# A mixer-and-experts layer on one core: another order and another split of the work before the first expert

### Which function is being tuned?

```python
u = ln(x) @ W_in                      # 64 -> 128 (x_ssm) + 16 (B) + 16 (C) + 8 (dt)
dA = softplus(dt + dt_bias) * -exp(A_log)
KV = einsum('bls,blhp->bhsp', B, V * dA[..., None])
y = einsum('bls,bhsp->blhp', C, KV) + V * D
x = x + (ln(y) * ln_gamma + ln_beta) @ W_out
t = ln(x)
w_dense = softmax over the two largest of (t @ Wg + bg), zero elsewhere
x = x + sum_e w_dense[:, e] * (gelu(t @ W1[e] + b1[e]) @ W2[e] + b2[e])
```

### What was edited?

Only `fill()` and what it calls are changed; `turn(g)` runs the same work from turn 1 on.

- `kv_of` for groups 0 to 2 multiplies v by b in fp32 (8 products) in place of three 16-bit products each (24). For these groups the low half of v (`v_lo`) and the split of b are not computed. `bd` has two buffers.
- In the fill the subtraction that makes the low half of u (`low_half`) goes from GpSimd to VectorE; in the turns it stays on GpSimd. The low half of w1 goes to VectorE, reading w1 unscaled, and ScalarE writes the high half in one pass (before: a scaling pass and a cast).
- On all engines group 0's chain (`kv_of`, `kg_of`, `rg_of`, `y_of`) stands ahead of group 1's projection, and group 1's inner output and group 3's transpose stand behind group 0's router. `add_bw` of groups 2 and 3 moves into turn 0.
- `finish_first_mix` reads group 0's output part from PSUM; the copy of it on ScalarE is left out.
- The loads of `w_vbd` are issued by SyncE, and the ScalarE table is loaded first.

```diff
@@ gpsimd
             def fill():
                 scales_in(0)
-                low_half(0)
                 scales_in(1)
-                low_half(1)
                 add_bw(0)
                 scales_in(2)
-                low_half(2)
-                low_w1(0)
+                inner_scales(0)
                 scales_in(3)
-                inner_scales(0)
-                low_half(3)
+                pool.wait_ge(S["x1_ready"], 1)
+                add_bw(1)
                 scales(0)
-                low_w1(1)
-                add_bw(1)
-                add_bw(2)
-                add_bw(3)
...
+                    if p in (3, 4) and g == 0:
+                        add_bw(p - 1)
@@ scalar
-            def scale_w1(part):
+            def high_w1(part):
...
-                act.activation(w1_2[:, cols], w1_2[:, cols], ACT.Copy, scale=WSCALE).then_inc(w1_scaled, 1)
-                act.wait_ge(w1_scaled, part + 1)
-                act.copy(w1_hi[:, cols], w1_2[:, cols]).then_inc(w1_high, 1)
+                act.activation(w1_hi[:, cols], w1_2[:, cols], ACT.Copy, scale=WSCALE).then_inc(w1_high, 1)
...
                     copy_vbd(0, part)
                 exp_a_log()
                 softplus(0)
+                prepare_weights()
                 copy_ut(1)
-                prepare_weights()
+                copy_rg_const()
+                copy_b1()
+                copy_bw()
+                high_w1(0)
+                copy_kvt(0)
+                copy_kg(0)
                 for part in range(3):
                     copy_vbd(1, part)
-                copy_rg_const()
-                copy_b1()
-                copy_kvt(0)
-                copy_kg(0)
-                softplus(1)
-                scale_w1(0)
-                scale_w1(1)
-                copy_ut(2)
                 for b in range(IMAGES):
                     squares(0, b)
-                for part in range(3):
-                    copy_vbd(2, part)
+                softplus(1)
+                copy_ut(2)
                 copy_kvt(1)
+                copy_vbd(2, 0)
                 copy_kg(1)
-                copy_ut(3)
+                copy_vbd(2, 1)
+                copy_vbd(2, 2)
+                high_w1(1)
+                flip_out(0)
                 softplus(2)
                 gelu_tables()
                 for b in range(IMAGES):
                     squares(1, b)
-                flip_out(0)
+                copy_ut(3)
                 tanh_of(0)
@@ tensor
+                        if g < FULL_K:
+                            ins = pe.matmul(kv_p(g)[:, 32 * b:32 * b + D_STATE], v[g % 2][:, cols],
+                                            bd[g % 2][:, t, 0:D_STATE], start=(t == 0), stop=True,
+                                            skip_group_check=True)
+                            continue
...
                     vbd_of(0, part)
                 prepare_weights()
                 transposes(1)
-                for part in range(3):
-                    vbd_of(1, part)
                 prepare_rg_const()
+                prepare_bw()
                 kv_of(0)
                 kg_of(0)
                 rg_of(0)
-                transposes(2)
+                for part in range(3):
+                    vbd_of(1, part)
                 for b in range(IMAGES):
                     y_of(0, b)
-                for part in range(3):
-                    vbd_of(2, part)
+                transposes(2)
                 kv_of(1)
+                vbd_of(2, 0)
                 kg_of(1)
+                vbd_of(2, 1)
+                vbd_of(2, 2)
                 rg_of(1)
-                transposes(3)
-                for b in range(IMAGES):
-                    y_of(1, b)
                 flip(0)
                 pe.wait_ge(w_split, 1)
                 logits_of(0)
-                pe.wait_ge(w_split_lo, 1)
+                for b in range(IMAGES):
+                    y_of(1, b)
+                transposes(3)
@@ vector
+            def low_half(g):
+
+                dve.wait_ge(S["us_hi"], g + 1)
+                dve.tensor_tensor(us[:, :, C:2 * C], u[:, :, :], us[:, :, 0:C], ALU.subtract).then_inc(S["us_ready"], 1)
+
+            def low_w1(part):
+
+                cols = slice(part * EXPERTS * HIDDEN // 2, (part + 1) * EXPERTS * HIDDEN // 2)
+                dve.wait_ge(w1_high, part + 1)
+                dve.scalar_tensor_tensor(out=w1_lo[:, cols], in0=w1_2[:, cols], scalar=WSCALE, in1=w1_hi[:, cols],
+                                         op0=ALU.mult, op1=ALU.subtract).then_inc(w_split_lo, 1)
...
                 centre_in(0)
                 stats_in(1)
                 scale_in(0)
+                low_half(0)
                 split_vbd()
+                prepare_weights()
                 centre_in(1)
                 scale_in(1)
-                prepare_weights()
+                low_half(1)
                 step_inputs(0)
-                split_b(0)
                 finish_weights()
                 steps(0)
                 scale_v(0)
                 stats_in(2)
                 centre_in(2)
-                step_inputs(1)
+                low_w1(0)
                 scale_in(2)
                 add_constant(0)
+                low_rg(0)
+                low_half(2)
+                step_inputs(1)
+                stats_in(3)
+                inner_variance(0)
                 steps(1)
-                stats_in(3)
-                split_b(1)
                 scale_v(1)
-                inner_variance(0)
-                centre_in(3)
-                scale_in(3)
-                split_router_weights()
-                step_inputs(2)
                 finish_first_mix()
                 ffn_stats(0)
+                ffn_centre(0)
                 add_constant(1)
-                ffn_norm(0)
+                centre_in(3)
+                ffn_scale(0)
                 ffn_split(0)
-                split_b(2)
+                low_rg(1)
+                step_inputs(2)
+                split_router_weights()
+                scale_in(3)
+                low_half(3)
+                top_two(0)
                 steps(2)
+                gate_weights(0)
                 scale_v(2)
-                top_two(0)
-                gate_weights(0)
+                low_w1(1)
```

More of the change, by code:

```diff
@@ L50, in sem @@
             return ctx.enter_context(nc.semaphore(name))
-        banks = [ctx.enter_context(nc.psum_tensor(f"bank{i}", [P, 1024], F32)) for i in range(4)]
+        psum = ctx.enter_context(nc.psum_tensor("bank", [P, 4096], F32))
+        banks = [psum[:, 1024 * i:1024 * i + 1024] for i in range(4)]
         def bank(i):
@@ L101, in build @@
         v_lo = sb("v_lo", [P, GT], F16)
-        bd = sb("bd", [P, TILES, BD])
+        bd = [sb(f"bd{i}", [P, TILES, BD]) for i in range(2)]
         b_hi = sb("b_hi", [P, TILES, D_STATE], F16)
@@ L212, in build @@
         PARTS = ((0, 3), (3, 6), (6, 8))
-        FILL_V, FILL_Y = 3, 2
+        FILL_V, FILL_Y, FULL_K = 3, 2, 3
         def vbd_p(g, part):
@@ L219, in vbd_p, with ut_p, kv_p, kg_p @@
             return to[:, 0:n * VBD].rearrange("p (t n) -> p t n", n=VBD)
+        def ut_p(g):
+            return (bank(2) if g == 2 else shared[1]).bitcast(F16)
         def yo_p(g, b):
             return bank(3 + b) if g < FILL_Y else shared[0]
-        kv_p, kg_p = shared[0][:, 0:P], shared[0][:, P:P + RG]
+        def kv_p(g):
+            return (shared[1] if g == 1 else shared[0])[:, 0:P]
+        def kg_p(g):
+            return (shared[1] if g == 1 else shared[0])[:, P:P + RG]
         rg_p = banks[3][:, :].rearrange("p (k n) -> p k n", k=2)[:, :, 0:IMAGES // 2 * RG]
-        ut_p, xt_p = shared[1].bitcast(F16), shared[1].bitcast(F16)
+        xt_p = shared[1].bitcast(F16)
         logits_p, wdt_p, sum_p = shared[1], shared[1], shared[1]
@@ L246, in has, with copied @@
             return 0 <= g < GROUPS
+        def copied(g, b):
+            return IMAGES * (g - 1) + b
         def added(g, e):
@@ L264, in build @@
         N_CONV, N_FFN = 16 * 7, 16 * 4
-        PREP_WC_PSUM, PREP_WVD_PSUM, PREP_MEAN, PREP_BW_PSUM, PREP_RGC, PREP_B1 = range(1, 7)
-        PREP_BW, PREP_WC, PREP_WVD, PREP_RGC_S, PREP_B1_S = range(1, 6)
+        PREP_WC_PSUM, PREP_WVD_PSUM, PREP_MEAN, PREP_RGC, PREP_B1, PREP_BW_PSUM = range(1, 7)
+        PREP_WC, PREP_WVD, PREP_RGC_S, PREP_B1_S, PREP_BW = range(1, 6)
         PREP_BETA, PREP_GW, PREP_WCPAD, PREP_WVD_D, PREP_J, PREP_W, PREP_NEGA = range(1, 8)
@@ L280, in _ @@
             load_x(1)
+            for rows in (slice(0, C), slice(C, P)):
+                sp.dma_start(w_vbd[rows, 0:D_INNER + D_STATE],
+                             W_in[:, 0:D_INNER + D_STATE]).then_inc(vbd_loaded, 16)
+                sp.dma_start(w_vbd[rows, D_INNER + D_STATE:VBD],
+                             W_in[:, D_INNER + 2 * D_STATE:]).then_inc(vbd_loaded, 16)
             sp.dma_start(b1_r[:, :], b1.rearrange("e (c p) -> (e c) p", p=P)).then_inc(b1_loaded, 16)
@@ L446, in _ @@
         def _(act):
```

(68 more changed lines are left out.)

36 lines of the change are left out of this document (13 added, 23 removed).

### Where does the old version spend its time?

The page is one execution under the profiler, slowest core; times in us unless marked ns, Lnnn a source line. Parts: engine busy times, 40 slices in busy tenths (PEclk is TensorE's granted clock), DMA queues, the critical chain, the costliest instruction groups (busy, mean ns, idle before and its releaser), DMA issues.

```text
span 320.6 us, 6295 instructions
## 1 busy us (share of the span) xinstructions
PE 281.7 (88%) x2116; PEld 119.3 (37%) x2116; DVE 234.0 (73%) x717; ACT 216.5 (68%) x424; POOL 163.3 (51%) x131
## 2 busy tenths in 40 slices
PE   0585644899999999999999999999999999899992
PEld 0464432533343434433343335342434223233330
DVE  4878999479959897898969896978676465921224
ACT  1358443897879877787879786976667666567550
POOL 5454573425784089706981498327812681432070
PEclk9999855899999999999999999999999999999998
DMA  4591000065163014501440126101710163127011
GB/s 119 121 213 27 1 0 2 5 125 138 28 171 74 0 39 122 139 4 40 114 132 20 35 81 154 34 19 52 182 51 7 50 176 72 33 67 188 13 35 33
DMA packets 48048, 23.37 MB, mean 73 GB/s; under 512 B 6912, under 2 KB 47504, under 8 KB 48016
## 3 DMA queue, kind: packets, MB, share of 16 engines
q1 hardware_dynamic: 46816, 22.84, 28.6%
q10 hardware_dynamic: 1200, 0.13, 0.3%
HBM read 20.59 MB, written 2.36 MB: 72 GB/s over the span
## 4 chain that ended last, share of the span: by engine, by line
PE 65%; ACT 9%; DVE 9%; issue 5%; DVEq 0%; ACTq 0%
PE bank L816 30%; PE bank L802 23%; ACT h L587 5%; PE bank L773 3%; PE bank L717 2%; ACT L519 2%; PE bank L789 2%; PE bank L829 1%; DVE hw L1177 1%; DVE wd L1180 1%; PE bank L736 1%; DVE xc L961 1%; PE bank L744 1%; PE bank L852 1%; ACT L523 1%
## 5 line engine op out<-in xcount | busy, mean ns | idle before, releaser
L587 ACT ACTIVATE h<-bank,b_c 128x1024 f32<-128x1024 f32 x128 | 136.0, 1112 | 41.6 <-PE bank L802 40.9
L816 PE MATMUL bank<-h,w_s 128*64 128x512 f32 x512 | 123.5, 604 | 0.0
L1190 DVE SCALAR_TENSOR_TENSOR wy<-bank,b_c,gb 128x512 f32<-128x512 f32 x64 | 47.5, 746 | 46.6 <-PE bank L816 45.6
L802 PE MATMUL bank<-xt,w_hi 64*128 64x512 f16 x512 | 77.9, 383 | 1.3 <-ACT h L587 0.9
L262 POOL TENSOR_TENSOR acc<-acc,wy 128x512 f32<-128x512 f32 x46 | 65.6, 1427 | 15.4 <-DVE wy L1190 12.7
L262 POOL TENSOR_TENSOR acc<-wy 128x512 f32<-128x512 f32 x8 | 10.2, 1270 | 88.4 <-PE bank L852 81.8
L816 PEld LDWEIGHTS bank<-h,w_s 128*64 128x64 f32 x512 | 31.2, 136 | 52.9 <-issue 50.9
L802 PE MATMUL bank<-xt,w_lo 64*128 64x512 f16 x256 | 49.1, 380 | 0.0
L802 PEld LDWEIGHTS bank<-xt,w_hi 64*128 64x128 f16 x512 | 19.5, 95 | 44.5 <-ACT h L587 21.1
L939 DVE BATCH_NORM_STATS2 st<-x 128x6 f32<-128x64 f32 x128 | 17.7, 211 | 18.9 <-POOL x L391 14.9
L673 PE MATMUL bank<-ident,us 128*128 128x128 f16 x64 | 6.6, 264 | 17.2 <-POOL us L359 10.7
(11 more groups left out here) (126 smaller groups left out, 433.0 us busy)
## 6 DMA issues: line engine op xcount, KB each, us to landing
gb<-gates_dram SPq DMA_DIRECT2D x128, 128.0 KB, 4.7
out_dram<-out_s SPq DMA_DIRECT2D x8, 256.0 KB, 2.3
w<-in_L_ffn_W_dram SPq DMA_DIRECT2D x2, 512.0 KB, 6.2
x<-in_x_dram SPq DMA_DIRECT2D x2, 256.0 KB, 3.3
x<-in_x_dram SPq DMA_DIRECT2D x1, 512.0 KB, 4.4
w_s<-in_L_ffn_W_dram SPq DMA_DIRECT2D x1, 512.0 KB, 7.0
gates_dram<-wdt SPq DMA_DIRECT2D x8, 32.0 KB, 1.8
w_vbd<-in_L_conv_W_in_dram ACTq DMA_DIRECT2D x2, 36.0 KB, 3.1
```

The costliest lines, as they stand in the source:

```text
L587: act.activation(h32[c % BUFS][:, :], z_p[c % 2][:, :], ACT.Gelu, bias=b1_c[:, c:c + 1], scale=1.0 / WSCALE).then_inc(S["h_ready"], 1)
L802: ins = pe.matmul(z_p[c % 2][:, k * HALF:(k + 1) * HALF], w[rows, c * P:(c + 1) * P], xt[g % 2][rows, part * HALF:(part + 1) * HALF], star ...
L816: ins = pe.matmul(y_p[e % 2][k * C:(k + 1) * C, :], w2_s[:, c, :], h32[c % BUFS][:, k * HALF:(k + 1) * HALF], start=(c == HALVES * e), sto ...
L1190: dve.scalar_tensor_tensor(out=wy[e % WBUFS][:, :], in0=y_p[e % 2], scalar=b2_c[:, e:e + 1], in1=gb[e][:, :], op0=ALU.add, op1=ALU.mult).t ...
```

### How fast was the old version?

| what | value |
|---|---|
| time, median of 3 runs | 322.25 us (321.29 to 322.34) |
| the profiled execution | 322.51 us, span 320.6 us, mean granted TensorE clock 0.964 |
| TensorE (PE) busy | 281.7 us, 88% |
| VectorE (DVE) busy | 234.0 us, 73% |
| ScalarE (ACT) busy | 216.5 us, 68% |
| GpSimd (POOL) busy | 163.3 us, 51% |

### Faster or slower?

New time over old: 0.9946, so faster.

The changed kernel takes 320.37 us (median of 13 runs, 318.32 to 321.29) beside 322.25 us (13 runs, 321.27 to 322.67): a ratio of 0.9946, 95% interval 0.9932 to 0.9959. That is 1.9 us less where 5.8 us were forecast. The profiled execution took 320.04 us, span 318.2 us, mean granted clock 0.971.

What follows compares the result with a forecast made beforehand. VectorE's chain before group 0's transpose was taken to bound the first expert's start, with TensorE busy from about 57 us. 8.5 us earlier, minus 3.7, plus half a us was given as about 5.5 us: 316.5 us, range 313 to 320.5.

Steps and rivals of the forecast that it cites:

- What bounded the fill of the kernel before: Fill: the chain of waits before the first expert lies on VectorE, which hands over to the transpose at 51.48 us.
- A transpose at about 43 us: End of the fill: the transpose of group 0 moves from 51.5 to about 43 us.
- The forecast's own terms (4.7 + 3 + 4, less 3 and 1.2): VectorE's fill: stretching 4.7, v_lo and b 3, group 0's work off group 1's path 4; less u's low halves, w1.
- the rest of its sum (less 3.7, plus 0.5): Transpose to first expert: 3.7 us given back, half a us of wait saved elsewhere in turn 0.
- The stretching beside GpSimd: VectorE's fill: centring, scaling and the halves of x take 7.3 us, alone about 2.6; about 4.7 us go.
- what it takes off VectorE: VectorE before the transpose: v_lo of two groups, 1.22 us each, and two splits of b leave; 3 us.
- The work handed back between the router and the first expert: Group 1's inner output (2.6 us) and group 3's transpose (1.0 us) now stand between router and first expert.
- The step that failed: First expert, 54.28 us before: its start was expected to move and the rest of the kernel with it.
- the half us that was added for turn 0: Turn 0: a wait of half a us saved, added to the gain at the first expert.
- The strongest way to the other side: Turn 0: moved-in work and a TensorE clock longer at half level could eat all the gain, 323.5 us.

### Why the prediction had the direction and missed the size

The main cause of the outcome: the lead of the first expert does not reach the end. It starts 3.6 us earlier (50.63 for 54.21 us), but behind it the pace is set by what comes last at the inner output of group 2, and that starts only 2.4 us earlier (69.88 for 72.26 us); the span is 2.4 us shorter, and the medians differ by 1.9 us. In the changed kernel two paths arrive there almost together. One is VectorE's list from group 1's inner variance to the sum of group 2's matrices: it starts 2.7 us earlier than before (55.45 for 58.17 us) and is 1.0 us longer (13.37 for 12.34 us), so the sum comes only 1.7 us earlier. The other is TensorE's own way from the first expert to group 1's transpose, 18.3 us for 17.6; in it the K products of group 2 take 1.7 us in fp32, where the 16-bit ones took 0.75 us. Of the 1.2 us lost, 0.75 us lie on this way and 0.45 us behind it, where TensorE now waits for the sum's low half (0.3 us); in the kernel before it came 0.8 us after that low half was there. That VectorE's list is a limit is shown by experiments; how the loss would divide without the changes of the clock is not.

- What bounded the fill of the kernel before was read rightly: VectorE's list up to the transpose of group 0. In the changed kernel it is no longer that list alone, since VectorE waits 3.8 us there for TensorE to get group 1's matrices ready, behind K in fp32. A transpose at about 43 us was forecast, 8.5 us earlier than 51.5; it came at 44.5 us, 7.0 us earlier. The forecast's own terms (4.7 + 3 + 4, less 3 and 1.2) add up to 7.5 us and not to 8.5. With 7.5 the rest of its sum (less 3.7, plus 0.5) gives 4.3 us and about 318 us instead of 316.5; and even 8.5 less 3.7 puts the first expert at 49.5 us and not near 48. So 1.0 us of the miss is addition, and another 0.4 us rounding. That the terms come so near the measured 7.0 us is in part luck, since K in fp32 cost the first expert 2.1 us for which there was no term.
- The stretching beside GpSimd was sized rightly (4.7 us): centring, scaling and halving took 7.3 us before and 2.5 us after. (The centring of 0.68 us that was read as beside a quiet GpSimd had a power of 128x8 elements beside it from 35.13 us on; beside an idle GpSimd it took the same 0.68 us in the changed kernel.) What was not said is that it is worth that only if GpSimd's work goes where VectorE doesn't pay for it. Put later in the kernel before with nothing else changed, it moved 4.9 us of stretching onto the next four operations, and the kernel took 323.2 us instead of 322.0 us. In the change two additions went into turn 0 and stretched a scaling and a cast there by 1.9 us, on the very chain that counts. With 16-bit K and those two put two steps later the kernel took 317.9 us, with 16-bit K alone 320.1 us, at nearly the same granted clock from the first expert to group 1's transpose (0.89 and 0.88). The Trainium skill states the rule on its page "SBUF — State Buffer", section "Who interferes with whom": a VectorE instruction with two SBUF inputs contends with a GpSimd instruction that reads SBUF, the shared port pair is an exclusive lock, and the order of issue decides who blocks. The trace agrees: with GpSimd's work put later, its subtraction started at 46.61 us and took 2.12 us; the split of b, issued at 46.70 us, went from 0.29 to 2.18 us and ended 0.15 us after it.
- K in fp32 stood in the sum only with what it takes off VectorE; its price on TensorE had no term and no reason for that. It took 3.35 and 3.59 us on the chain for groups 0 and 1, where the 24 products in 16 bits take 0.8 us. Undoing it brought the first expert 2.1 us earlier. Yet the time stayed at 320.1 us for 320.4 us, since TensorE then waited 1.6 us for VectorE's sum, so this missed term explains the late first expert and, alone, not the late end. The Trainium skill says on its page "TensorE: Matmul & The Clock Gate", section "Weight-path perf modes — Fast Weight Load (FWL) and DoubleRow", that the fast load of weights is not used for FP32; the trace agrees, with one load each 209 ns in fp32 and each 27 ns in 16 bits in the fill.
- The work handed back between the router and the first expert was forecast with 3.7 us and measured 3.4 us (7.0 us of lead at the transpose, 3.6 us at the first expert).
- The step that failed is the first: "I expect that start to move and the rest of the kernel to move with it". Of 3.6 us at the first expert 2.4 us reached the span, and the half us that was added for turn 0 did not come either: 1.7 us of the miss. The rest moves along only while TensorE, once started, waits for nobody and has no more to do than before. Putting 1.8 us of VectorE's work ahead of group 1's inner variance gave the whole gain back (322.2 us), with the start of the first expert 0.25 us later, less work for TensorE, and the clock in that trace at 1.00 where that of the change had 0.79. Taking the 1.9 us of stretching out of VectorE's list, with 16-bit K, gained 2.2 us. With the inner variance of group 1 put ahead of the gates on VectorE, nothing else touched, the changed kernel took 317.7 us; with 16-bit K as well, 316.9 us. That the latter is near the forecast of 316.5 us confirms nothing: it is another kernel, and the forecast's sum does not give its own number.
- The strongest way to the other side named the work moved into turn 0 and the clock, and feared for the whole gain (323.5 us). That is the direction in which the loss lay, at 1.2 us of span. How much of it is the clock stays open: it read half from 57.7 to 60.6 us in the trace of the change, and VectorE reached the first weighting at 67.21 us and TensorE's product for it ended at 67.22 us, so both paths were tied there. A full clock alone bought nothing where VectorE's list was longer (span 320.0 us), and a clock no better than that of the change (0.91 in both behind the first expert) did not keep the kernel with 16-bit K and the earlier variance from 315.2 us; no run held the clock and left the list as it was.

### What carries over to other kernels?

Where a pipeline is filled by hand (its first groups are prepared by a list of their own), the start of the first dense stage is not the finish line: follow the next group's chain through the first turn, and cost the lead at the first place where the dense engine waits or nearly waits. Work put at the end of a fill list stands ahead of that chain, so a cheap operation that opens a long chain across engines (here 0.17 us of variance ahead of 13.4 us) belongs ahead of everything it doesn't need. Moving work off a contended moment is worth something only when the new place is priced as well.

### What did the runs show of the hardware that was not expected?

- A product in fp32 with 128x128 weights from v and 16 columns is two loads and two products, 16 for the 8 tiles. Their spacing was 209 and 224 ns in the fill (3.35 and 3.59 us for 16) and 109 ns at 55.6 us (1.74 us), where the granted clock read 1.00, the 2.4 GHz level. The 16-bit products of K are 27 ns apart in the fill.
- The clock row could not be trusted here ahead of its first change. In the trace of the changed kernel it reads 1.00 up to 33 us, yet the projection's products (152 columns, 16 bits) are 126 ns apart at 25.5 to 27.3 us, the same as at 38.4 to 39.6 us where it reads 0.50, and 66 ns apart at 52.2 us where it reads 1.00. So the first part of the fill ran at the 1.2 GHz level. The spacing of like products tells the level better than the row does. The timeline after, TensorE, start us and duration us:

```profile
26.11 0.33 PE L728 MATMUL bank<-vbd_hi,ut 128*128 128x152 f16 x1
26.24 0.33 PE L728 MATMUL bank<-vbd_lo,ut 128*128 128x152 f16 x1
...
38.47 0.33 PE L728 MATMUL bank<-vbd_lo,ut 128*128 128x152 f16 x1
38.60 0.33 PE L728 MATMUL bank<-vbd_hi,ut 128*128 128x152 f16 x1
...
52.28 0.23 PE L728 MATMUL bank<-vbd_lo,ut 128*128 128x152 f16 x1
52.35 0.23 PE L728 MATMUL bank<-vbd_hi,ut 128*128 128x152 f16 x1
```
